# x and the output in a step-major layout, and one BATCH_NORM_STATS2 for two interleaved tiles

## The edit

The input x is handed to the kernel as (step, partition, tile, channel) in place of token order, and the output comes back in that order; each partition's 8 tiles of a step then lie together in memory, 4 KB instead of eight runs of 512 bytes. The row numbers for the tail's gather and scatter are computed from the token numbers with shifts and masks.

Now it reads two tiles interleaved, so that the even places are one tile and the odd places the other; its result is used as it stands, with 1/DIM put into the scale of the operation that follows, and the 8 aggregations of each step are gone in stages one and three. The tail keeps its aggregations.

```diff
-    x_tok = x.rearrange("b i j d -> (b i j) d")
-    out_tok = out.rearrange("b i j d -> (b i j) d")
+    out_rows = out.rearrange("s p t d -> (s p t) d")
...
-        bn = sb("bn", [P, 2, 2 * TILES, 6])
-        mv = sb("mv", [P, 2, 2 * TILES, 2])
+        bn = sb("bn", [P, 2, TILES, 2, 3])
+        mv = sb("mv", [P, GROUPS, 2])
+        MEAN, SQUARES = 1, 2
+
+        def mean_of(b, t):
+            return bn[:, b, t // 2, t % 2, MEAN:MEAN + 1]
...
+        def two_tiles(v):
+            return v.rearrange("p t d -> p d t")
+
+        def six(v):
+            return v.rearrange("p t k -> p (t k)")
...
-                sp.dma_start(xin[:, b], x_step[2 * i + b]).then_inc(s_xin[b], 16)
+                sp.dma_start(xin[:, b], x[2 * i + b]).then_inc(s_xin[b], 16)
...
-                sp.dma_start(wv[:, 2, b].rearrange("p h (c d) -> p (h c) d", c=TILES), x_step[2 * i + b]).then_inc(s_x3[b], 16)
+                sp.dma_start(wv[:, 2, b].rearrange("p h (c d) -> p (h c) d", c=TILES), x[2 * i + b]).then_inc(s_x3[b], 16)
...
-                sp.dma_start(out_step[s], late_arena[:, 1, b].rearrange("p h (c d) -> p (h c) d", c=TILES)).then_inc(s_ost[b], 16)
+                sp.dma_start(out[s], late_arena[:, 1, b].rearrange("p h (c d) -> p (h c) d", c=TILES)).then_inc(s_ost[b], 16)
...
                 dve.wait_ge(s_xin[b], 16 * (i + 1))
-                for t in range(2 * TILES):
-                    last = nc.vector.bn_stats(bn[:, b, t], xin[:, b, t])
+                dve.wait_ge(s_xhp, mark(1, s - 2, 1))
+                settle(dve, s_tick_dve)
+                for q in range(TILES):
+                    last = nc.vector.bn_stats(six(bn[:, b, q]), two_tiles(xin[:, b, 2 * q:2 * q + 2]))
                 last.then_inc(s_bn, 1)
                 dve.wait_ge(s_bn, mark(1, s, 1))
-                dve.wait_ge(s_xhp, mark(1, s - 2, 1))
-                settle(dve, s_tick_dve)
-                for t in range(2 * TILES):
-                    last = nc.vector.bn_aggr(mv[:, b, t], bn[:, b, t])
-                last.then_inc(s_ag, 1)
-                dve.wait_ge(s_ag, mark(1, s, 1))
-                nc.vector.tensor_scalar(vv[:, b], mv[:, b, :, 1], 1.0 + EPS, EPS_CONV_IN * EPS,
+                nc.vector.tensor_scalar(over_tiles(vv[:, b]), bn[:, b, :, :, SQUARES], (1.0 + EPS) / DIM, EPS_CONV_IN * EPS,
                                         ALU.mult, ALU.add).then_inc(s_var, 1)
...
-                for c in range(TILES):
-                    last = nc.vector.bn_stats(bn[:, b, TILES * h + c], summed[:, b, h, c])
+                for q in range(TILES // 2):
+                    last = nc.vector.bn_stats(six(bn[:, b, TILES // 2 * h + q]), two_tiles(summed[:, b, h, 2 * q:2 * q + 2]))
...
-            def aggregate3(i, b):
+            def moments3(i, b):
                 s = 2 * i + b
                 dve.wait_ge(s_bn, mark(1, STEPS + s, 1))
                 dve.wait_ge(s_n3, mark(2, s - 2, 2))
                 settle(dve, s_tick_dve)
-                for t in range(2 * TILES):
-                    last = nc.vector.bn_aggr(mv[:, b, t], bn[:, b, t])
-                last.then_inc(s_ag, 1)
-
-            def moments3(i, b):
-                s = 2 * i + b
-                dve.wait_ge(s_ag, mark(1, STEPS + s, 1))
-                nc.vector.tensor_scalar(minus[:, b], mv[:, b, :, 0], -1.0, None, ALU.mult)
-                nc.vector.tensor_scalar(vv[:, b], mv[:, b, :, 1], 1.0, EPS, ALU.mult, ALU.add).then_inc(s_v3, 1)
+                nc.vector.tensor_scalar(over_tiles(minus[:, b]), bn[:, b, :, :, MEAN], -1.0, None, ALU.mult)
+                nc.vector.tensor_scalar(over_tiles(vv[:, b]), bn[:, b, :, :, SQUARES], 1.0 / DIM, EPS,
+                                        ALU.mult, ALU.add).then_inc(s_v3, 1)
...
-            nc.vector.tensor_copy(rowidx[:, :], rowpick[:, 0, :]).then_inc(s_ri, 1)
+            link(nc.vector.tensor_copy(token[:, :], rowpick[:, 0, :]))
+            nc.vector.tensor_scalar(rowpart[:, 0], token[:, :], STEP_BITS, STEP_BITS, ALU.logical_shift_right, ALU.logical_shift_left)
+            nc.vector.tensor_scalar(rowpart[:, 1], token[:, :], P - 1, TILE_BITS, ALU.bitwise_and, ALU.logical_shift_left)
+            link(nc.vector.tensor_scalar(rowpart[:, 2], token[:, :], P_BITS, 2 * TILES - 1, ALU.logical_shift_right, ALU.bitwise_and))
+            link(nc.vector.tensor_tensor(rowpart[:, 0], rowpart[:, 0], rowpart[:, 1], ALU.bitwise_or))
+            nc.vector.tensor_tensor(rowidx[:, :], rowpart[:, 0], rowpart[:, 2], ALU.bitwise_or).then_inc(s_ri, 1)
+            dve.wait_ge(s_ri, 1)
+            nc.vector.tensor_copy(rowf[:, :], rowidx[:, :])
```

More of the change, by code:

```diff
@@ L16 @@
+import math
 from contextlib import ExitStack
@@ L37 @@
 PARTS = 3
+P_BITS = 7
+TILE_BITS = 3
+STEP_BITS = P_BITS + TILE_BITS
 EPS_CONV_IN = 1e-6
@@ L86, in build @@
           gate_w, gate_b, weight1, weight2, out):
-    GRID, DIM = x.shape[1], x.shape[3]
+    STEPS, DIM = x.shape[0], x.shape[3]
     EXPERTS, _, HIDDEN = weight1.shape
-    TOKENS = GRID * GRID
+    TOKENS = STEPS * 2 * CHUNK
+    GRID = math.isqrt(TOKENS)
+    assert GRID * GRID == TOKENS
     NT = GRID // P
-    STEPS = TOKENS // (2 * CHUNK)
     HC = HIDDEN // P
@@ L213, in build, with over_tiles @@
         rowsign = sb("rowsign", [2 * PARTS, 2])
-        bn = sb("bn", [P, 2, 2 * TILES, 6])
-        mv = sb("mv", [P, 2, 2 * TILES, 2])
+        bn = sb("bn", [P, 2, TILES, 2, 3])
[3 more added lines that the diff above has]
+            return bn[:, b, t // 2, t % 2, MEAN:MEAN + 1]
+        def over_tiles(v):
+            return v.rearrange("p (q t) -> p q t", t=2)
+        def two_tiles(v):
+            return v.rearrange("p t d -> p d t")
+        def six(v):
+            return v.rearrange("p t k -> p (t k)")
         vv = sb("vv", [P, 2, 2 * TILES])
@@ L254, in build @@
         scatidx = sb("scatidx", [P, GROUPS], I32)
+        token = sb("token", [P, GROUPS], I32)
+        rowpart = sb("rowpart", [P, 3, GROUPS], I32)
+        rowf = sb("rowf", [P, GROUPS])
         scatf = sb("scatf", [P, GROUPS])
@@ L299, in build @@
         s_bn = sem("s_bn")
-        s_ag = sem("s_ag")
         s_var = sem("s_var")
@@ L390, in build @@
         left_w, right_w, gate_w_d = by_channel(left_d), by_channel(right_d), by_channel(gate_d)
-        x_step = x_tok.rearrange("(s t p) d -> s p t d", t=2 * TILES, p=P)
         left_r = left_d.rearrange("c (p t j) -> c p t j", t=NT, p=P)
@@ L398, in build @@
         stat_r = stat_d.rearrange("(o q) (s n) -> s o q n", o=1, n=2 * CHUNK)
-        out_step = out_tok.rearrange("(s t p) d -> s p t d", t=2 * TILES, p=P)
         N_CONST = 5 + 1 + 8 + 1
@@ L602, in centre_rest @@
                 for t in range(CENTRED, 2 * TILES):
-                    last = nc.gpsimd.tensor_scalar(xhat[:, b, t], xin[:, b, t], mv[:, b, t, 0:1],
+                    last = nc.gpsimd.tensor_scalar(xhat[:, b, t], xin[:, b, t], mean_of(b, t),
                                                    rs[:, b, t:t + 1], ALU.subtract, ALU.mult)
@@ L712, in _ @@
             for g in range(GROUPS):
-                pool.indirect_dma_start(xg[:, g, :], None, out_tok, bass.IndirectOffsetOnAxis(rowidx[:, g:g + 1], 0)).then_inc(s_gat, 16)
+                pool.indirect_dma_start(xg[:, g, :], None, out_rows, bass.IndirectOffsetOnAxis(rowidx[:, g:g + 1], 0)).then_inc(s_gat, 16)
             nc.gpsimd.memset(win2_words[1], 0.0).then_inc(s_clear, 1)
@@ L720, in _ @@
             for g in range(GROUPS):
-                pool.indirect_dma_start(out_tok, bass.IndirectOffsetOnAxis(scatidx[:, g:g + 1], 0), yg[:, g, :], None,
+                pool.indirect_dma_start(out_rows, bass.IndirectOffsetOnAxis(scatidx[:, g:g + 1], 0), yg[:, g, :], None,
                                         bounds_check=TOKENS - 1, oob_is_err=False).then_inc(s_scat, 16)
@@ L901, in link @@
                 dve.wait_ge(s_dve, chain[0])
-            for s_, n in ((s_bn, 1), (s_ag, 1), (s_var, 1), (s_xhat, 1), (s_prod, 4), (s_acc, 1),
+            for s_, n in ((s_bn, 1), (s_var, 1), (s_xhat, 1), (s_prod, 4), (s_acc, 1),
                           (s_w3, 2), (s_r3, 1), (s_v3, 1), (s_m3, 2)):
@@ L933, in centre @@
                 for t in range(CENTRED):
-                    last = nc.vector.tensor_scalar(xhat[:, b, t], xin[:, b, t], mv[:, b, t, 0:1],
+                    last = nc.vector.tensor_scalar(xhat[:, b, t], xin[:, b, t], mean_of(b, t),
                                                    rs[:, b, t:t + 1], ALU.subtract, ALU.mult)
@@ L1109, in stage3 @@
                         statistics3(*shifted(i, b, -1), 1)
-                        aggregate3(*shifted(i, b, -1))
                         moments3(*shifted(i, b, -1))
@@ L1176, in _ @@
             dve.wait_ge(s_rows, 64)
-            nc.vector.tensor_copy(rowidx[:, :], rowpick[:, 0, :]).then_inc(s_ri, 1)
+            link(nc.vector.tensor_copy(token[:, :], rowpick[:, 0, :]))
[6 more added lines that the diff above has]
+            nc.vector.tensor_copy(rowf[:, :], rowidx[:, :])
```

(19 more changed lines are left out.)

## What the kernel has to compute

```python
x = x + conv(_ln_c(x), ...)          # _ln_c: layer norm without weights, eps 1e-6
t = _to_tokens(x)
t = t + ffn(_ln_t(t), ...)           # _ln_t: layer norm without weights, eps 1e-5

def conv(x, ...):                    # layer_norm: eps 1e-5
    xn = layer_norm(x, norm_a, norm_b)
    left = (xn @ Wl + bl) * sigmoid(xn @ Wlg + blg)
    right = (xn @ Wr + br) * sigmoid(xn @ Wrg + brg)
    out_gate = sigmoid(xn @ Wog + bog)
    out = einsum('bkjd,bkid->bijd', left, right) / n
    return (layer_norm(out, on_a, on_b) * out_gate) @ Wo + bo

def ffn(x, ...):                     # 64 experts, each picks its top 8 of all tokens
    probs = softmax(einsum('bsd,ed->bse', x, gate_w) + gate_b, axis=1)
    # gather the picked tokens, pool them per expert, two matmuls with a GELU between,
    # and add the weighted results to the picked tokens
```

## Where the time went without the edit

| what | before |
|---|---|
| median time (3 runs) | 3180.3 us |
| lowest and highest | 3177.96 and 3189.99 us |
| the profiled execution, its own time | 3181.94 us |
| the profiled execution, span | 3180.1 us |
| busy: TensorE, VectorE, ScalarE, GpSimd | 2664.8, 2707.8, 2375.4, 1899.8 us |
| DMA | 873.01 MB, mean 275 GB/s |

### Its profile

The page is one execution under the profiler, slowest core; times in us unless marked ns, Lnnn a source line. Parts: engine busy times, 40 slices in busy tenths (PEclk is TensorE's granted clock), DMA queues, the critical chain, the costliest instruction groups (busy, mean ns, idle before and its releaser), DMA issues.

```text
span 3180.1 us, 69636 instructions
## 1 busy us (share of the span) xinstructions
PE 2664.8 (84%) x15070; PEld 2139.5 (67%) x15070; DVE 2707.8 (85%) x8274; ACT 2375.4 (75%) x4284; POOL 1899.8 (60%) x2343
## 2 busy tenths in 40 slices
PE   7999999999999989989999956767767767676745
PEld 5777777777777778888888854555555545455523
DVE  7999999999999979999999996878778778787872
ACT  6888888888888877888888855877777777776740
POOL 8888888888888860000000006877778778787842
PEclk9999999999999999999999987999999999999977
DMA  5777777777777768999999967999999998998946
GB/s 192 260 258 258 260 262 259 263 260 258 258 259 264 259 253 318 332 322 332 340 335 329 335 232 247 275 293 283 282 289 289 290 295 269 287 285 278 282 141 196
DMA packets 668228, 873.01 MB, mean 275 GB/s; under 512 B 29223, under 2 KB 523970, under 8 KB 668194
## 3 DMA queue, kind: packets, MB, share of 16 engines
q1 hardware_dynamic: 659394, 855.31, 79.3%
q10 hardware_dynamic: 8448, 16.78, 1.5%
q0 software_dynamic: 352, 0.53, 0.2%
HBM read 492.97 MB, written 379.52 MB: 274 GB/s over the span
## 4 chain that ended last, share of the span: by engine, by line
PE 53%; DMA 27%; DVE 6%; issue 6%; ACT 4%; SPq 2%; POOL 1%; ACTq 0%; DVEq 0%; POOLq 0%
PE banks L1254 33%; DMA statrow<-stat_d 15%; DMA arena<-left_d 11%; PE banks L1322 9%; PE banks L1243 4%; PE banks L1313 3%; PE banks L1323 2%; ACT arena L792 2%; ACT work L862 1%; PE banks L1288 1%; PE banks L1340 1%; PE banks L1332 1%; DVE arena L1001 1%; DVE bn L1070 1%; SPq L470 1%
## 5 line engine op out<-in xcount | busy, mean ns | idle before, releaser
L1254 PE MATMUL banks<-x_parts,w_parts 128*128 128x512 f32 x4320 | 1104.6, 404 | 0.8 <-POOL x_parts L609 0.8
L1254 PEld LDWEIGHTS banks<-x_parts,w_parts 128*128 128x128 f32 x4320 | 770.5, 189 | 220.6 <-DVE arena L944 83.8
L1288 PE MATMUL banks<-left_parts,right_parts 128*128 128x384 f32 x3456 | 630.9, 340 | 60.7 <-ACT arena L793 50.2
L1288 PEld LDWEIGHTS banks<-left_parts,right_parts 128*128 128x128 f32 x3456 | 602.8, 190 | 88.9 <-issue 85.3
L862 ACT ACTIVATE work<-arena,nmr,rs 128x128 f32<-128x128 f32 x1152 | 458.9, 481 | 215.1 <-POOL nmr L678 206.0
L642 POOL COPY rcol<-late 128x8 f32 (+1 forms) x144 | 28.7, 199 | 717.3 <-ACT late L808 717.3
L647 POOL TENSOR_TENSOR arena<-arena,work 128x512 f32<-128x512 f32 x288 | 360.7, 1274 | 158.2 <-DVE arena L1050 157.9
L1322 PE MATMUL banks<-wo_sb,arena 128*128 128x128 f32 x2304 | 422.4, 314 | 0.1
L944 DVE SCALAR_TENSOR_TENSOR arena<-banks,cols,arena 128x512 f32<-128x512 f32 x576 | 404.6, 742 | 18.1 <-ACT arena L758 7.5
L1322 PEld LDWEIGHTS banks<-wo_sb,arena 128*128 128x128 f32 x2304 | 383.2, 205 | 32.5 <-issue 3.2
L609 POOL TENSOR_TENSOR x_parts<-xn,x_parts 128x512 fp32r<-128x512 f32 x288 | 374.2, 1300 | 4.6 <-ACT x_parts L746 4.6
(11 more groups left out here) (173 smaller groups left out, 4534.2 us busy)
## 6 DMA issues: line engine op xcount, KB each, us to landing
arena<-in_x_dram SPq DMA_DIRECT2D x144, 512.0 KB, 3.7
left_d<-arena SPq DMA_DIRECT2D x144, 512.0 KB, 2.6
right_d<-arena SPq DMA_DIRECT2D x144, 512.0 KB, 3.4
gate_d<-arena SPq DMA_DIRECT2D x144, 512.0 KB, 4.2
arena<-right_d SPq DMA_DIRECT2D x128, 576.0 KB, 5.8
arena<-left_d SPq DMA_DIRECT2D x128, 576.0 KB, 6.8
mixed_d<-arena SPq DMA_DIRECT2D x128, 576.0 KB, 4.3
work<-mixed_d SPq DMA_DIRECT2D x144, 512.0 KB, 4.3
```

The costliest lines, as they stand in the source:

```text
L1254: last = nc.tensor.matmul(ps[2 + k][:, :], w_parts[:, wq, k], x_parts[:, xq, b, c], start=((wq, xq) == TERMS[0]), stop=((wq, xq) == TERMS[ ...
L1288: last = nc.tensor.matmul(ps[NT * b + t][:, 0:GRID], lr_parts[RIGHT][:, rq, b, k, t * P:(t + 1) * P], lr_parts[LEFT][:, lq, b, k], start=( ...
```

## Forecast, written ahead of the run

The prediction took the DMA queue to bound stage three, then GpSimd: a step of 7.89 us falls to 6.8, 1.08 x 144 = 155 us less, with about 1 us added in the tail, giving 3,025 us, range 2,955 to 3,100.

## On the chip

Run time went down by 2.9%.

| what | before | after |
|---|---|---|
| median time | 3181.63 us (4 runs) | 3095.65 us (4 runs) |
| lowest and highest | 3177.96 and 3189.99 us | 3078.97 and 3103.79 us |
| the profiled execution, span | 3180.1 us | 3077.0 us |
| busy: TensorE, VectorE, ScalarE, GpSimd | 2664.8, 2707.8, 2375.4, 1899.8 us | 2588.5, 2428.7, 2363.5, 1889.3 us |
| DMA | 873.01 MB, 275 GB/s | 873.00 MB, 284 GB/s |

The recorded ratio is 0.9707 (95% interval 0.9671 to 0.9744); the medians are 86 us apart, 2.7%. From the first and last starts of single lines in the two traces that difference splits up as follows.

A forecast was written before the change was run, and what follows sets the result against it.

The forecast's parts named there:

- 155 us of gain: Stage three: a step falls from 7.89 to 6.8 us, 1.08 x 144 = 155 us less in all.
- Stage one should not move: Stage one: no change, as TensorE is busy all 1,000 us at full clock; cheaper loads and statistics only widen slack.
- The queue bounds stage three: Stage three before the change: DMA is 0.92 busy and TensorE waits for statrow, so the queue sets the 7.89 us step.
- TensorE's wait of 123 us for this row: Stage three: TensorE waits 123 us for statrow, a step's last load, taken as a sign that the queue bounds.
- About 2 us a step of DMA time, or nearer 1: Stage three: long runs save about 2 us of 7.25 busy DMA time a step, nearer 1 if 2-KB runs are dearer.
- 36 per MB for long runs: Main queue: long runs cost 36 engine-us per MB and short ones some 68, taking long runs as equal in both stages.
- GpSimd then bounds, at 6.8 us a step: Stage three after the change: GpSimd, 6.2 us busy a step, becomes the limit, with an expected step of 6.8 us.
- VectorE's saving of about 1 us a step: Stage three: VectorE loses 61 us of aggregations, perhaps 25 of 155 of BN_STATS2, and a handover, about 1 us a step.
- The handover: Stage three, VectorE: one handover goes with the aggregations, counted within the saving of about 1 us a step.
- GpSimd's wait for the variances: Stage three: GpSimd's 49 us wait for vv gets shorter because VectorE's work shrinks.
- The fear that reading every 128th element would be slow: Stage one: a two-tile BATCH_NORM_STATS2 over 1 us would put VectorE past TensorE, near 3,290 us; chance of slower 0.03.

## Afterwards

### Why the prediction held its range, and where its sum failed

The change took the median from 3181.63 to 3095.65 us, 2.7% (2.9% by the recorded ratio), for two causes. Shorter statistics let VectorE return TensorE's accumulator banks sooner in stage one, worth 36 us in the traces. In stage three both parts shortened a step that goes round through one small load; the two traces differ by 69 us there, of which some 50 us remain between medians (86 less 36, an estimate). The prediction, 3,025 us with a range of 2,955 to 3,100, had the direction right; its 155 us of gain was nearly twice the 86 us measured, and it put all of it in stage three. That it held its range is partly luck: it did so by 4 us, two of the four executions took over 3,103 us, and without the 36 us of stage one, which it had put at nothing, the median would have been near 3,132 us.

**"Stage one should not move" was wrong.** It rested on TensorE being busy for 1,000 of 1,000 us. Ends of matmuls are modelled and their records overlap, so that column stays at 1,000 whether the engine waits a little between banks or not. The wait stood in the waits of the kernel before, from 100 to 1100 us (engine, line and what it waited for, us in total, times, longest):

```profile
PEld banks L1254 <- DVE arena L944: 76.5, 248, 0.4
```

The weight load of the next projection waited twice a step for VectorE's product, the operation that empties a bank. VectorE ran its operations in order, and statistics, aggregations and a wait for GpSimd's root stood between the products. After the change that line is gone, and VectorE waits instead, in the same stretch:

```profile
DVE arena L957 <- ACT arena L775: 221.0, 257, 1.1
```

Fifteen matmuls of the chain, which had taken 3.51 and 3.68 us in turn, then take 3.45. With the new statistics and the old layout stage one took 1121.7 us, with the new layout and the old statistics 1159.0 us: the statistics did all of it, and the cheaper loads of x none. VectorE's busy time there fell from about 7.3 to 6.0 us a step: 0.64 us were the aggregations, 0.19 the statistics, and 0.47 the five centring operations of a step, whose count and shape did not change. How much each of these is worth is not separated. By the page "Perfetto Trace Analysis" of the Trainium skill, section "Identifying the Most-Contended Engine", matmul busy time does not tell how near TensorE is to its limit, and busy time of weight loads does better. This trace agrees: weight loads went from 777 to 823 us in 1,000 while the matmul column did not move.

**"The queue bounds stage three", by its throughput, was wrong.** The DMA share of 0.92 was read as a limit. The layout alone took that share to 0.83 and the rate only from 285 to 287 GB/s, and the loop of stage three from 1125.0 to 1109.8 us. The statistics alone, with every short packet in place, got 291 GB/s and 1098.8 us. With one small load of 36 KB a step left out of the kernel before, 1.7% of the bytes, the short packets passed at 297 GB/s and the loop took 1062.0 us. With half of x left out of stage three of the changed kernel, an eighth of the bytes, the loop lost only 11 of 1056 us. So the engines had room at a share of 0.92; the share alone did not say that they were the limit. The same section of the Trainium skill's page "Perfetto Trace Analysis" advises against judging DMA by the occupancy of its 16 engines; this trace agrees, with 0.92 in one kernel and 0.83 in the other at nearly the same rate.

**What held stage three was a round in order.** The load of that small row waits for the end of a projection, because it reuses the row's buffer. In the chain it lands 2.6 to 5.2 us later, and five times in 700 us 7.8 to 10.5. In TensorE's order the matmul that reads the next step's row stands ahead of this step's projection, so the round closes once a step although the row has two buffers. The chain of the kernel before gives the load 44% of the stretch and the projection's two lines 29%. With the load left out, and the queue's wait for the projection kept, the loop of the kernel before went from 1125.0 to 1062.0 us, three times what its bytes are worth. The prediction saw TensorE's wait of 123 us for this row and took it as a sign of a full queue; it was one leg of this round. How much of a landing is spent behind the store and the x that the queue issued before it is not separated.

How the two parts of the change shortened the step is shown only in outline. With the layout alone the row stood on the chain less often, 48 times in 700 us in place of 73, but it landed no sooner there (a median of 4.2 us in place of 4.0). With the statistics alone the row's share of the chain fell from 43% to 13% and GpSimd's operations came ahead of it. By the ratios the layout alone took 1.1%, the statistics alone 1.7% and both 2.9%: the two add up, within the noise. The loops of the traces, 15, 26 and 69 us shorter, seem to say otherwise, but they come from single executions, and that of the changed kernel is the quickest of four that differ by 25 us.

**"About 2 us a step of DMA time, or nearer 1" was the lower end.** The main queue went from 51.7 to 45.0 engine-us per MB, with 2.1 MB a step 0.9 us of 16 engines. The term that was mis-sized is the 36 per MB for long runs, solved from the shares of two stages: with long runs only, the queue spent 42.7 per MB in stage one (71.7% of 16 engines for 268.94 MB in 1,000 us) and 45.0 in stage three. The solution priced a short run alike in both stages, and it is not: where a quarter of the bytes was short, in stage one, making it long took 0.9 off the price (from 43.6), and where half was short, in stage three, 6.7.

**"GpSimd then bounds, at 6.8 us a step" was not the limit that the kernel ran at.** A step of the loop took 1056.0/143 = 7.39 us. With GpSimd's root of 1.65 us replaced by a multiply of 0.2 us the loop did not get shorter; it grew to 1121.1 us, and the chain was the round of the row and the projection alone. With the row's load left out of the changed kernel the whole kernel lost 75 us by the medians, and GpSimd led the chain: a step took 7.26 us while TensorE's granted clock was 0.85, and 6.72 us at 1.00. So 6.8 us was near what lies below the round, but the prediction had no term for the round, and the round stayed. Two limits lie close together after the change, and taking one away does not show the whole price of the other. Why the round grew with the shorter root is not settled.

**VectorE's saving of about 1 us a step was two thirds of that.** Its busy time in stage three fell from 603.65/95 = 6.35 to 575.83/101 = 5.70 us a step, 0.65 us. Eight aggregations (61.0/95 = 0.64 us) and 0.2 us of BATCH_NORM_STATS2 went; one scaling that reads the interleaved results gave 0.2 back, as told below. The handover was not saved: VectorE's wait for its own last result stayed at 0.22 us a step. That GpSimd's wait for the variances would shorten was right: 78.1 us in the whole loop before, 2.8 after. The fear that reading every 128th element would be slow did not come true: two tiles took 419 ns in place of two times 278, at 356 ns from one to the next in place of two times 205 (204.9 us for 576, 235.9 for 1,152).

### What to carry to other kernels

A TensorE that is busy in every microsecond by the profile can still be waiting: look at the waits of its weight loads, and at what empties its banks. A high DMA share, likewise, is a limit only if the rate goes up when bytes become cheaper; before that, follow the chain and see whether a small transfer sits in a round with the work that frees its buffer. Where VectorE's order holds up products, an operation saved anywhere in that order can be worth something, even though its result is needed much later. Before two traces are compared by a few tens of microseconds, see where each stands among the executions of its kernel and which clock it was granted.

### What the runs showed of the hardware that was not expected

- In stage three the first scaling of a step, which now reads the six-number results of BATCH_NORM_STATS2 directly, went from 172 to 393 ns with the new statistics, under either layout (393 with the old layout too, 172 with the new layout and the old statistics). The second one, on the same results, stayed at 158 to 165 ns. It is not the reading alone: in stage one the scaling that does the same took 175 ns, and 179 before. What makes the difference is not shown.
- Centring on VectorE, 128 elements per instruction, went from 521 to 432 ns, also by the statistics alone (431 ns), while its count and shape are the same. What it met before is not shown by these runs.
- TensorE's granted clock differed in stage three from run to run. Between 2150 and 2850 us its mean (1.00 is the upper of its two levels, 2.4 GHz, and the lower is 1.2 GHz) was 0.95 before, 0.96 after, and 0.91 with the root shortened, where TensorE waited 2.05 us a step for the row. It was 0.87 and 0.89 with the row's load left out, where that wait was gone but those for the exponentials (130.1 and 129.4 us, 86.0 before) were longer.
- The clock and the step go together inside the traces as well. In stretches of 100 us the kernel before took 7.43 us a step at 0.98 (2250 to 2350 us) and 8.40 at 0.93 (2850 to 2950 us), the changed kernel 6.88 at 1.00 (2050 to 2150 us) and 7.72 at 0.95 (2150 to 2250 us). The changed kernel without the row's load took 7.26 us a step over 600 us at a mean of 0.85, and 6.72 over 200 us at 1.00. Which of the two drives the other is not shown.
